# Cross attention on array halves: scores as three passes over two row halves, values over two column halves

## What was changed

Scores: the queries and the keys are each held as a high and a low fp32r half; two heads of a pair share 64 rows, and the two pairs of a group of 128 rows are multiplied on rows 0 to 63 and 64 to 127, one after the other, each into its own PSUM bank, in three passes. Work goes by 8 double pairs `i`, in two halves of 512 keys. Values: 64 value columns of a pair are stationary, on columns 0 to 63 or 64 to 127, and the transposed probabilities (128 columns) stream; the output comes out transposed, is copied by ScalarE (`ot_evac`) and transposed back (`back`). VectorE makes a low half of every K part (`k_low`); ScalarE takes over the scaling of the wq and wo rows, the scale diagonal and two copies. The order of parts, and of the high and low halves of later weights (item 9), is different.

```diff
+        k_hl = [[keys_a[:, KEYS * g:KEYS * (g + 1)] for g in range(4)],
+                [keys_a[:, 4 * KEYS:5 * KEYS], keys_b[:, 0:KEYS], keys_b[:, KEYS:2 * KEYS], hl[:, 8 * ITEM:8 * ITEM + KEYS]]]
+        q_block = nc.alloc_sbuf_tensor_at("q_block", [P, 2, 4 * B, P], F32R, offset=qd_at)
...
+            def k_low(n):
+
+                _, c, g = parts[n]
+                t = slice((c % 2) * CH, (c % 2 + 1) * CH)
+                v.wait_ge(k_out, k_before[n])
+                nc.vector.scalar_tensor_tensor(k_hl[1][g][:, t], proj[n % 2][:, :], bkT[:, g:g + 1], k_hl[0][g][:, t],
+                                               ALU.add, ALU.subtract).then_inc(k_lo, 1)
...
+                    nc.vector.tensor_tensor_reduce(sbuf[:, w % 3, CH * c:CH * (c + 1)], sps[:, CH * h2:CH * (h2 + 1)],
+                                                   mask[:, CH * c:CH * (c + 1)], -1.0, 3e38, ALU.add, ALU.min,
+                                                   accum_out=nmax[:, m:m + 1]).then_inc(s_red, 1)
...
+            def ot_evac(i):
+                act.wait_ge(pv_mm, i + 1)
+                if i >= 2:
+                    act.wait_ge(ot_mm, i - 1)
+                copy(ot[i % 2], pvp[:, P * (i % 4):P * (i % 4 + 1)]).then_inc(ot_r, 1)
...
-            def scores(w):
-                b, u = w // NPAIR, w % NPAIR
-                if w:
-                    pe.wait_ge(s_red, w)
-                for c in range(2):
-                    last = nc.tensor.matmul(sps[:, CH * c:CH * (c + 1)], qdv[:, b, u, :], kbuf[:, u // 2, CH * c:CH * (c + 1)],
-                                            start=True, stop=True)
+            def scores(i, c):
+                b, g = i // 4, i % 4
+                n = 2 * i + c
+                if n:
+                    pe.wait_ge(s_red, 2 * n)
+                t = slice(CH * c, CH * (c + 1))
+                for j, (wi, mi) in enumerate(((0, 0), (1, 0), (0, 1))):
+                    for h2 in range(2):
+                        rr = slice(64 * h2, 64 * (h2 + 1))
+                        last = nc.tensor.matmul(sps[:, CH * h2:CH * (h2 + 1)], q_hl[wi][rr, B * g + b, :], k_hl[mi][g][rr, t],
+                                                start=j == 0, stop=j == 2)
                 last.then_inc(s_mm, 1)
...
-                for t in range(8):
-                    if t == 4:
-                        pe.wait_ge(pt_d, w + 1)
-                    last = nc.tensor.matmul(pvp[:, 64 * u:64 * (u + 1)], ptbuf[:, w % 2, P * t:P * (t + 1)],
-                                            vbuf[b][:, t, 64 * u:64 * (u + 1)], start=(t == 0), stop=(t == 7))
...
+            def values(i):
+                b, g = i // 4, i % 4
+                pe.wait_ge(pt_a, 2 * i + 2)
+                pe.wait_ge(pt_d, 2 * i + 2)
+                if i:
+                    pe.wait_ge(ot_r, i)
+                for t in range(8):
+                    for h2 in range(2):
+                        last = nc.tensor.matmul(pvp[64 * h2:64 * (h2 + 1), P * g:P * (g + 1)],
+                                                vbuf[b][:, t, P * g + 64 * h2:P * g + 64 * (h2 + 1)],
+                                                ptbuf[h2][:, P * t:P * (t + 1)], start=t == 0, stop=t == 7)
+                last.then_inc(pv_mm, 1)
+
+            def back(i):
+                pe.wait_ge(ot_r, i + 1)
...
+                nc.tensor.transpose(misc[:, P * (i % 4):P * (i % 4 + 1)], ot[i % 2], ident[:, :]).then_inc(ot_mm, 1)
...
+            scores(7, 0)
+            p_transposes(12)
+            back(5)
+            p_transposes(13)
+            scores(7, 1)
+            values(6)
             row_of_scales(1)
-            values(2 * NPAIR - 2)
-            p_transposes(2 * NPAIR - 1)
-            pe.wait_ge(o_done, 4)
-            values(2 * NPAIR - 1)
+            p_transposes(14)
+            back(6)
+            p_transposes(15)
+            values(7)
+            keep_warm(proj[1], 3)
+            back(7)
             pe.wait_ge(sw_row, 2)
             keep_warm(proj[1], 12)
```

More of the change, by code:

```diff
@@ L51, in build @@
         hl = sb("hl", [P, 2 * (W13 + W2) * 2], F32R)
[L52 to L59, removed]
+        vbuf = [area[:, 5120 + 4096 * b:5120 + 4096 * (b + 1)].rearrange("p (t n) -> p t n", t=8) for b in range(B)]
+        sbuf = area[:, 13312:16384].rearrange("p (r k) -> p r k", r=3)
+        wq_raw = area[:, 13312:15360].rearrange("p (t n) -> p t n", t=4)
+        wo_raw = area[:, 15360:17408].rearrange("p (t n) -> p t n", t=4)
+        wq_int = area[:, 9216:10240].bitcast(BF16).rearrange("p (t n) -> p t n", t=4)
+        wo_int = area[:, 10240:11264].bitcast(BF16).rearrange("p (t n) -> p t n", t=4)
         EW = W13 + W2
@@ L90, in build @@
         qd = sb("qd", [P, 2048])
-        qdv = qd[:, :].rearrange("p (b j q) -> p b j q", b=B, j=NPAIR)
+        area_at = base + 4 * RAW * ITEM
+        x_at = area_at + 4 * (17408 + 2 * (W13 + W2) * 2)
+        yT_at = x_at + 4 * 4 * D
+        qd_at = yT_at + 4 * (4 * D + KEYS)
+        keys_a = nc.alloc_sbuf_tensor_at("keys_a", [P, 5120], F32R, offset=area_at)
+        keys_b = nc.alloc_sbuf_tensor_at("keys_b", [P, 2048], F32R, offset=yT_at)
+        k_hl = [[keys_a[:, KEYS * g:KEYS * (g + 1)] for g in range(4)],
+                [keys_a[:, 4 * KEYS:5 * KEYS], keys_b[:, 0:KEYS], keys_b[:, KEYS:2 * KEYS], hl[:, 8 * ITEM:8 * ITEM + KEYS]]]
+        q_block = nc.alloc_sbuf_tensor_at("q_block", [P, 2, 4 * B, P], F32R, offset=qd_at)
+        q_hl = [q_block[:, i, :, :] for i in range(2)]
         krT = qd[:, 0:1024].rearrange("p (j t) -> p j t", j=8)
@@ L117, in build @@
         small = sb("small", [P, 64])
+        ot = [tmp[:, P * i:P * (i + 1)] for i in range(2)]
+        pick = [small[:, 40 + i:41 + i] for i in range(2)]
         rsum = sb("rsum", [P, 32])
@@ L219, in build @@
             parts += [("K", c, g) for g in range(4)] + [("V", c, t) for t in range(4)]
[L220 to L224, removed]
+        tail = "V20 V21 V22 V23 V30 V31 V32 V33 K20 K30 K21 K31 K22 K32 K23 K33"
+        parts += [(p[0], int(p[1]), int(p[2])) for p in tail.split()]
         k_before = [sum(p[0] == "K" for p in parts[:n + 1]) for n in range(len(parts))]
@@ L396, in hi, with k_hi, scale_weights @@
                 copy(where[q][0][:, 0:w], raw[:, q % RAW, 0:w]).then_inc(hi_done, 1)
-            def k_evac(n):
+            def k_hi(n):
                 _, c, g = parts[n]
                 act.wait_ge(proj_mm, n + 1)
-                nc.scalar.activation(kbuf[:, g, (c % 2) * CH:(c % 2 + 1) * CH], proj[n % 2][:, :], ACT.Identity,
+                nc.scalar.activation(k_hl[0][g][:, (c % 2) * CH:(c % 2 + 1) * CH], proj[n % 2][:, :], ACT.Identity,
                                      bias=bkT[:, g:g + 1]).then_inc(k_out, 1)
-            ks = [n for n, p in enumerate(parts) if p[0] == "K"]
+            def scale_weights(src, n):
+                act.wait_ge(rs_ready, n + 1)
+                for t in range(4):
+                    nc.scalar.activation(src[:, t, :], src[:, t, :], ACT.Identity,
+                                         scale=small[:, 16 * n + 8 + t:16 * n + 9 + t]).then_inc(w_scaled, 1)
             for i, (q, k) in enumerate(pieces):
@@ L409, in _ @@
             act.wait_ge(bk_in, 16)
-            k_evac(ks[0])
-            k_evac(ks[1])
+            k_hi(0)
             hi(2)
-            k_evac(ks[2])
-            k_evac(ks[3])
+            k_hi(1)
+            k_hi(2)
+            k_hi(3)
             hi(3)
+            scale_weights(wq_raw, 0)
             def wT_evac(dst, n):
@@ L420, in wT_evac @@
                     copy(dst[:, 2 * k2:2 * k2 + 2, :].rearrange("p k n -> p (k n)"), tps[k2][:, :].bitcast(BF16)).then_inc(wT_ready, 1)
-            hi(4)
-            for n in ks[4:8]:
-                k_evac(n)
+            act.wait_ge(xqT_mm, 1)
+            copy(xqT[:, :], misc[:, 0:256].bitcast(BF16)).then_inc(xqT_ready, 1)
+            act.wait_ge(consts, 6)
+            act.wait_ge(rs_ready, 1)
+            for t in range(4):
+                nc.scalar.activation(dg[:, t, :], ident[:, :], ACT.Identity, scale=small[:, 4 + t:5 + t]).then_inc(diag, 1)
+            hi(4)
+            k_hi(8)
+            scale_weights(wo_raw, 1)
+            k_hi(9)
+            k_hi(10)
+            k_hi(11)
+            act.wait_ge(sw_mm, 1)
+            copy(swrow[:, :], misc[:, :]).then_inc(sw_row, 1)
             wT_evac(wqT, 0)
             hi(5)
+            act.wait_ge(qT_mm, 1)
+            act.wait_ge(pick_set, 8)
+            for i in range(2):
+                nc.scalar.activation(q_hl[0][:, :, S * i:S * (i + 1)],
+                                     misc[:, :].rearrange("p (j q) -> p j q", q=S), ACT.Identity,
+                                     scale=pick[i]).then_inc(q_hi, 1)
             wT_evac(woT, 1)
             def exp_pair(w):
-                act.wait_ge(nm_ready, w + 1)
+                act.wait_ge(nm_ready, w // 2 + 1)
                 s = sbuf[:, w % 3, :]
```

(306 more changed lines are left out.)

57 lines of the change are left out of this document (40 added, 17 removed).

## The computation

```python
def _w8a8_linear(x, w, b):
    qx, sx = _dyn_quant(x)           # rows to integers -127..127
    qw, sw = _quant_weight(w)
    return jnp.einsum('bnc,oc->bno', qx, qw) * (sx * sw[:, 0]) + b
...
q = _w8a8_linear(x, wq, bq).reshape(B, N, H, D).transpose(0, 2, 1, 3)     # B 2, N 64, H 16, D 32
k = (cond @ wk.T + bk).reshape(B, L, H, D).transpose(0, 2, 1, 3)          # L 1024
v = (cond @ wv.T + bv).reshape(B, L, H, D).transpose(0, 2, 1, 3)
scores = jnp.einsum('bhnd,bhld->bhnl', q, k) * inv_sqrt_d + mask[:, None]
attn = jax.nn.softmax(scores, axis=-1)
o = jnp.einsum('bhnl,bhld->bhnd', attn, v)
return _w8a8_linear(o.transpose(0, 2, 1, 3).reshape(B, N, C), wo, bo)
```

## Baseline

| what | value |
|---|---|
| time, median of 3 runs | 369.62 us (369.56 to 370.41) |
| the profiled execution: its own time / its span | 370.22 us / 368.4 us |
| busy share of the span | PE 95%, PEld 81%, DVE 72%, ACT 52%, POOL 4% |
| chain that ended last | PE 81%, DVE 13%, ACT 2% |
| scores matmuls (L1114) | 64 instructions, 30.8 us busy |
| values matmuls (L1136) | 256 instructions, 30.4 us busy |
| transposes of the probabilities (L1124) | 128 instructions, 16.6 us busy |

### Its profile

One profiled execution on the slowest core, in us unless ns is written; L12 is line 12 of the kernel. 1 busy time (PEld: TensorE's weight loads), 2 busy tenths in 40 slices (PEclk: granted clock), 3 DMA queues, 4 the chain that ended last, 5 costly groups with the idle time before them and its releaser, 6 DMA issues.

```text
span 368.4 us, 5094 instructions
## 1 busy us (share of the span) xinstructions
PE 351.8 (95%) x1972; PEld 297.9 (81%) x1972; DVE 263.8 (72%) x388; ACT 193.1 (52%) x264; POOL 15.8 (4%) x35
## 2 busy tenths in 40 slices
PE   6999999999999999999999889889799999999995
PEld 5888777787777787778988669679699999999993
DVE  2888937332233237777549989877999999999994
ACT  4542314322222235663046859753778888787861
POOL 1300000000000100000200020020000000000000
PEclk9999999999999999999999999999999999999999
DMA  7995300300000110226735477927199999999200
GB/s 210 414 352 207 114 2 29 114 2 0 2 0 0 40 48 23 93 85 230 269 109 218 113 264 287 358 93 255 57 354 351 347 353 346 360 346 360 83 2 28
DMA packets 17768, 63.71 MB, mean 173 GB/s; under 512 B 2352, under 2 KB 2480, under 8 KB 15824
## 3 DMA queue, kind: packets, MB, share of 16 engines
q1 hardware_dynamic: 17056, 61.02, 46.6%
q0 software_dynamic: 688, 2.36, 2.1%
HBM read 63.11 MB, written 0.26 MB: 172 GB/s over the span
## 4 chain that ended last, share of the span: by engine, by line
PE 81%; DVE 13%; ACT 2%; DMA 1%; issue 1%; POOL 0%; POOLq 0%; SPq 0%; DVEq 0%
PE proj L996 11%; PE proj L998 11%; PE proj L997 11%; PE sps L1114 8%; PE pvp L1136 8%; PE pvp L1368 6%; DVE hl L608 4%; PE tps L1124 4%; PE sps L996 3%; PE sps L998 3%; PE sps L997 3%; PE pvp L1372 3%; DMA raw<-in_ctx 1%; PE tps L1359 1%; PE proj L1054 1%
## 5 line engine op out<-in xcount | busy, mean ns | idle before, releaser
L385 ACT ACTIVATE hl<-raw 128x2048 fp32r<-128x2048 f32 (+3 forms) x39 | 55.8, 1431 | 26.9 <-PE proj L998 18.9
L996 PE MATMUL proj<-hl 128*128 128x512 f32 x128 | 55.5, 434 | 2.1 <-DVE hl L679 2.1
L385 ACT ACTIVATE hl<-area 128x1408 fp32r<-128x1408 f32 (+1 forms) x39 | 54.0, 1414 | 4.4 <-PE tps L998 4.4
L998 PE MATMUL proj<-hl 128*128 128x512 f32 x128 | 51.1, 399 | 0.0
L997 PE MATMUL proj<-hl 128*128 128x512 f32 x128 | 50.8, 397 | 0.0
L432 ACT ACTIVATE area<-area,nmax 128x1024 f32<-128x1024 f32 x16 | 18.4, 1152 | 61.7 <-DVE nmax L729 61.7
L885 DVE TENSOR_TENSOR hl<-area,hl 128x1408 fp32r<-128x1408 f32 x26 | 42.1, 1617 | 1.1 <-ACT hl L385 1.1
L608 DVE TENSOR_TENSOR hl<-raw,hl 128x2048 fp32r<-128x2048 f32 (+1 forms) x19 | 40.2, 2116 | 2.1 <-ACT hl L385 2.1
L726 DVE CUSTOM_DVE_ANT_0 area<-sps,mask 128x1024 f32<-128x1024 f32 x16 | 19.6, 1224 | 24.2 <-PE sps L1114 23.9
L1136 PEld LDWEIGHTS pvp<-area 128*128 128x128 f32 x256 | 30.4, 192 | 2.1 <-ACT area L385 0.6
L996 PEld LDWEIGHTS proj<-hl 128*128 128x128 f32 x128 | 24.7, 193 | 9.0 <-DVE hl L679 2.4
(11 more groups left out here) (236 smaller groups left out, 660.1 us busy)
## 6 DMA issues: line engine op xcount, KB each, us to landing
area<-in_w1r SPq DMA_DIRECT2D x12, 704.0 KB, 6.7
area<-in_w3r SPq DMA_DIRECT2D x12, 704.0 KB, 8.0
area<-in_w2r SPq DMA_DIRECT2D x12, 512.0 KB, 4.3
raw<-in_wom SPq DMA_DIRECT2D x4, 1024.0 KB, 4.8
raw<-in_ctx SPq DMA_DIRECT2D x3, 1024.0 KB, 10.6
raw<-in_wqu SPq DMA_DIRECT2D x4, 768.0 KB, 4.3
raw<-in_w1r SPq DMA_DIRECT2D x4, 704.0 KB, 6.6
raw<-in_w3r SPq DMA_DIRECT2D x4, 704.0 KB, 8.0
```

What stands on the lines that cost most here:

```text
L385: return nc.scalar.activation(o, i, ACT.Copy)
L996: nc.tensor.matmul(o, w[0], m[0], start=start, stop=False)
L998: return nc.tensor.matmul(o, w[0], m[1], start=False, stop=stop)
```

## Expected

TensorE was taken to bound the attention. From 369.6 us, 30 came off for overlapped scores and values and 10.6 went on for added work, waits, end and start: about 350, forecast as 351 us, range 345 to 361.

## Measured

The edit saved 4.3% of the run time.

The changed kernel takes 353.8 us (median of 4 runs, 353.23 to 354.59) against 369.59 us for the kernel before, measured beside it: a ratio of 0.957, 95% interval 0.9543 to 0.9596. That is 15.8 us less. The prediction was 351 us with a range of 345 to 361.

The account below looks back on a forecast made before the run.

Parts of the forecast that it names:

- TensorE as the bound: In the attention TensorE has no gap and sets the time; what it is relieved of shortens the kernel, 30 us less.
- added work: In the attention, eight transposes back and three warming matmuls cost TensorE about 1.6 us.
- The values: Attention values: 128 f32 matmuls of 128 streaming columns, column halves overlapping, take 15 us instead of 27.7.
- The scores: Attention scores: 96 fp32r matmuls of 512 columns, row halves at once, take 11 us instead of 28.3.
- The idle time: Last double pairs, without K or V parts to fill waits: 6 us of TensorE idle.
- The end: End of the attention: copy and transpose of the last output add 1 us.
- The start and the moved weight halves: Low halves of K at the start and weight halves moved after attention add 2 us together.
- The way to the other side: In the attention the halves do not overlap; scores and values take 52 us, kernel 372 us; chance of slower 0.05.
- one kind of overlap alone: In the attention only scores or only values overlap across halves: kernel near 360 us; no separate chance given.

## Looking back

### Why the prediction was right

The forecast was 351 us, faster, and 353.8 us was measured. The main cause is that two matmuls on the two halves of the array (64 rows each for the scores, 64 columns each for the values) run at once. With the changed kernel kept as it is, but each scores matmul on all 128 rows and each values matmul on all 128 columns, the time is 370.2 us, the time of the kernel before (369.8 us beside it); the rows alone give 5.1 us of it (358.9 us), the columns the other 11.3.

- TensorE as the bound. It was said that TensorE has no gap in the attention and that what it is relieved of shortens the kernel. Right: it had 0.3 us of idle in the 112.8 us before, its busy time fell by 22.3 us, and 15.8 us reached the end. The fall itself was expected larger, 30 us less 1.6 of added work; the item on the scores says why.
- The values, 27.7 us to 15. Right: eight double pairs (four heads each) at 1.90 us are 15.2 us. That it is the overlap, and not the smaller weight load, is shown by two runs: with all columns 3.57 us, and with one column half issued wholly ahead of the other 3.26 us and 363.2 us in all.
- The scores, 28.3 us to 11. The overlap was right, the size was not, and this is the term that was mis-sized: 16 groups of six matmuls at 0.90 us each group are 14.4 us. The sum took three steps of 0.23 us and left out that TensorE goes over from the whole array to halves and back. The change into a group costs 0.21 us (0.90 us instead of 0.69) and the change out of it 0.15 us (the transposes behind it take 1.02 us instead of 0.87): 0.36 us above the sum, 5.8 us over 16 groups. So the row halves brought a net 5.1 us instead of 11. (With all rows the same scores and transposes took 1.37 and 0.87 us.) This is more than the whole miss of 2.8 us.
- The idle time, 6 us for the last double pairs. Too much: 4.3 us in all, 4.0 more than before. One stall of 1.35 us is not of the last pairs: VectorE makes the low half of a later weight ahead of a reduction that was ready. With the high and low halves of three such weights cut to 16 of 2048 columns, the kernel took 351.6 us, and 2.7 us of idle remained.
- The end, 1 us for the copy and the transpose back of the last output. Right: from the end of the values to the first matmul of the latent attention it was 10.5 us (174.4 to 184.9) and is 11.6 (156.0 to 167.6).
- The start and the moved weight halves, 2 us. Too much. The first scores come at 63.5 us, with one more K or V part of 2.8 us already done than before, where they came at 61.6: that is 0.9 us earlier, not later. In the latent attention, where the moved weight halves are made, 0.4 us is lost: the changed kernel is 17.3 us ahead at its start and 16.9 at its end.
- The way to the other side, 372 us if the halves don't overlap. It did not come about; with the overlap taken away by hand the time is 370.2 us, so its price was near. Its reason held too: TensorE then works 3.9 us less than before the change (347.9 against 351.8), forecast 4, and the waits eat most of that up (3.4 us of idle in the attention, 0.3 before). For one kind of overlap alone near 360 us was forecast, and with the columns alone it is 358.9.

The prediction was thus right in direction and mechanism. That the number came so near is in part luck, as two misses nearly cancel: 5.8 us of changes between half and whole array that were not in the sum, and about 4.5 us that were allowed for start, waits and moved halves and did not come. Put into the sum of 350.2 us, these give 351.5 us. Of the 2.3 us left, 1.2 lie between profiles and medians (the two profiled spans are 17.0 us apart, the medians 15.8), 0.3 in the values and the end, and 0.4 behind two groups of values: the first whole-array step of the K or V part behind them takes 0.43 us instead of 0.23. The rest was not traced.

"TensorE: Matmul & The Clock Gate" of the Trainium skill says in its Part 3, "Measured speedup vs the span model", that four row tiles of 32 rows gain a factor of 3.07 and three column tiles 2.38. No run here has such tiles; two halves took the six scores matmuls from 1.37 to 0.90 us (a factor of 1.5) and sixteen values matmuls from 3.57 to 1.90 (1.9), each with the change into the halves in it.

### What to carry to other kernels

Where a matmul fills its array with zeros or uses half its rows or columns, put two on the two halves: on this kernel the second one was free, and the whole gain hung on that (370.2 us without it, 353.8 with it), not on the three passes. Price it with the change between half and whole array at either side, 0.15 to 0.21 us each here: that ate 0.36 of the 0.69 us which overlap saved on six scores matmuls, and little of the 1.67 us which a group of values saved, so make the runs on halves long. And when TensorE gets quicker, look at once at what stands ahead of a ready reduction in VectorE's queue; such a split cost 1.35 us here.

### What the runs showed of the hardware that was not expected

- The order of issue is not quite the order of running between row halves. With three passes of one half issued ahead of three of the other, the trace shows the pairs starting together (about 10 ns apart; 2 to 4 ns with alternating issue) and the group at 0.90 us, as with alternating issue (354.1 against 353.8 us). On column halves, with 16 instructions of one ahead of 16 of the other, the second half started ahead of only the last three instructions of the first. The look-ahead was thus at least two matmul instructions in the one case and three in the other; its rule is open, and other lengths were not tried. "TensorE: Matmul & The Clock Gate" of the Trainium skill says in Part 3, "The mechanism", that matmuls start and end in program order; here the names of the tiles in the trace and the time say otherwise across row halves, and the measurement decides.
- A change between halves and whole array lengthens two steps between starts: into row halves 0.31 and 0.34 us instead of 0.23 each, out of them 0.33 instead of 0.23 and 0.17 instead of 0.11. It costs 0.21 us going in and 0.15 coming out, and the weight load at each change starts with its own matmul and not with the one ahead.
- Plain f32 matmuls on row halves overlap as well: two of 512 columns in 1.06 us, where full ones take 0.88 each.
